# A software-pipelined attention and tree kernel: jobs of a batch at other slots

### What is the reference?

```python
def attn(x, w_qkv, w_o):                       # 16 heads of 8, 256 positions
    Q, K, V = einsum('bsm,qhkm->qbhsk', x, w_qkv)
    scores = where(causal, einsum('bhsk,bhtk->bhst', Q, K) / sqrt(8), -inf)
    o = einsum('bhst,bhtk->bhsk', softmax(scores), V)
    return einsum('bsd,md->bsm', heads_joined(o), w_o)

def ffn(x, Wq, routers, leaf_keys, leaf_values, Wout_w, Wout_b):
    gate = sigmoid((x @ Wq.T) @ routers.T)     # 255 nodes of a tree of depth 8
    for level in range(8):                     # products of the branch probabilities
        lp = lp * branch(gate, level)          # 256 leaves
    return (lp @ leaf_values) @ Wout_w.T + Wout_b

x = x + layernorm(attn(layernorm(x)))          # x is 32 x 256 x 128, float32
x = x + layernorm(ffn(layernorm(x)))
```

### Which lines change?

Almost every slot constant gets another value: the store of a batch stands at slot 83 in place of 98, with the jobs in between closer together. As the slots are taken modulo 12, the small jobs also meet other jobs in their slots. The code of the jobs, their order within a slot, their buffers and their waits stay as they were. The last step in the pipeline, `T_STORE // SLOTS`, becomes 6 in place of 8.

```diff
-J_QK, T_QK_REST, T_QK_MID, T_QK_LOW, T_SPILL, T_STACK = 11, 12, 13, 14, 16, 19
-J_V = 27
-T_MAX = 28
-T_MSPLIT = 38
-J_M, T_MROWS = 41, 42
-T_EXP = 46
-T_PV = (50, 53, 56, 59)
-T_ORAW = 60
-J_O = 64
-J_OT, J_Y = 66, 68
-T_LN2_STATS, T_LN2_NORM, T_X1 = 68, 70, 69
-T_LN3_STATS = 71
-J_X1T, J_Z = 72, 79
-T_TREE = 80
-J_LPT, J_RET = 86, 94
-T_LN4_STATS, T_LN4_NORM, T_OUT, T_STORE = 94, 96, 96, 98
+J_QK, T_QK_REST, T_QK_MID, T_QK_LOW, T_SPILL, T_STACK = 11, 12, 13, 14, 15, 17
+J_V = 18
+T_MAX = 26
+T_MSPLIT = 36
+J_M, T_MROWS = 39, 40
+T_EXP = 44
+T_PV = (49, 51, 55, 57)
+T_ORAW = 58
+J_O = 60
+J_OT, J_Y = 62, 64
+T_LN2_STATS, T_LN2_NORM, T_X1 = 64, 66, 65
+T_LN3_STATS = 67
+J_X1T, J_Z = 68, 70
+T_TREE = 71
+J_LPT, J_RET = 77, 79
+T_LN4_STATS, T_LN4_NORM, T_OUT, T_STORE = 79, 81, 81, 83
```

### What does the profiler show before the change?

One profiled execution on the slowest core, in us unless ns is written; L12 is line 12 of the kernel. 1 busy time (PEld: TensorE's weight loads), 2 busy tenths in 40 slices (PEclk: granted clock), 3 DMA queues, 4 the chain that ended last, 5 costly groups with the idle time before them and its releaser, 6 DMA issues.

```text
span 538.3 us, 23649 instructions
## 1 busy us (share of the span) xinstructions
PE 473.5 (88%) x9075; PEld 322.5 (60%) x9075; DVE 405.8 (75%) x1468; ACT 438.3 (81%) x1226; POOL 183.5 (34%) x402
## 2 busy tenths in 40 slices
PE   1458889999999999999999999999999999999953
PEld 1334555666666666666666666666666666666643
DVE  4247677888888888888888888888888888886231
ACT  1322778899999999999999999999999999988853
POOL 6100012244334443333333443344433333233352
PEclk9998899999999999999999999999999999999985
DMA  2033333333333333333333333333333333310000
GB/s 68 29 110 92 108 116 103 93 105 104 111 110 102 95 102 112 101 101 108 103 100 104 104 108 112 112 94 101 105 110 100 104 102 105 94 54 13 12 21 19
DMA packets 59586, 49.11 MB, mean 91 GB/s; under 512 B 11090, under 2 KB 53330, under 8 KB 59474
## 3 DMA queue, kind: packets, MB, share of 16 engines
q1 hardware_dynamic: 59474, 47.60, 29.7%
HBM read 30.02 MB, written 16.78 MB: 87 GB/s over the span
## 4 chain that ended last, share of the span: by engine, by line
PE 53%; DVE 24%; issue 9%; SPq 5%; ACT 3%; DMA 3%; POOL 2%; DVEq 0%; POOLq 0%; ACTq 0%
PE misc L780 21%; PE smax L780 12%; PE pvps L780 7%; DVE mx L730 5%; PE sexp L780 5%; DVE mx L737 4%; PE misc L910 2%; DVE mx L725 2%; DVE mx L733 2%; PE misc L874 2%; SPq L361 2%; DVE onorm L765 2%; SPq L364 2%; PE misc L926 2%; DVE stats L646 2%
## 5 line engine op out<-in xcount | busy, mean ns | idle before, releaser
L600 ACT ACTIVATE probs<-sexp 128x512 f32<-128x512 f32 x320 | 192.6, 606 | 10.3 <-PE sexp L780 4.7
L780 PE MATMUL smax<-kd,qs 48*64 48x256 bf16 (+3 forms) x2048 | 126.2, 234 | 0.0
L780 PE MATMUL sexp<-qs,kd 51*64 51x256 bf16 (+3 forms) x2048 | 123.4, 231 | 0.0
L725 DVE TENSOR_REDUCE mx<-smax 128x2 f32<-128x512 f32 x128 | 86.1, 672 | 20.8 <-PE smax L780 20.4
L730 DVE TENSOR_REDUCE mx<-smax 128x2 f32<-128x384 f32 x128 | 70.5, 551 | 38.3 <-PE smax L780 38.1
L780 PE MATMUL smax<-mask,identb 64*64 64x256 bf16 (+1 forms) x640 | 89.0, 275 | 11.1 <-DMA qs<-spill 6.1
L780 PE MATMUL pvps<-probs,vaug 128*32 128x256 f32 (+3 forms) x2048 | 96.1, 305 | 0.0
L404 POOL TENSOR_TENSOR rstd<-vare,neghalf 128x2 f32<-128x2 f32 x128 | 89.1, 696 | 10.0
L780 PE MATMUL sexp<-identb,mask 64*64 64x256 bf16 (+1 forms) x640 | 87.7, 271 | 0.7 <-ACT probs L600 0.7
L780 PEld LDWEIGHTS smax<-kd,qs 48*64 48x64 bf16 x2048 | 88.0, 109 | 0.4
L780 PEld LDWEIGHTS sexp<-qs,kd 51*64 51x64 bf16 x2048 | 86.0, 107 | 0.0
(11 more groups left out here) (106 smaller groups left out, 972.7 us busy)
## 6 DMA issues: line engine op xcount, KB each, us to landing
spill<-parts SPq DMA_DIRECT2D x32, 384.0 KB, 2.7
kd<-spill SPq DMA_DIRECT2D x64, 96.0 KB
qs<-spill SPq DMA_DIRECT2D x64, 96.0 KB
xin<-in_L_attn_x_dram SPq DMA_DIRECT2D x32, 128.0 KB, 2.5
kd<-spill SPq DMA_DIRECT2D x64, 64.0 KB
qs<-spill SPq DMA_DIRECT2D x64, 64.0 KB
out_dram<-outb SPq DMA_DIRECT2D x32, 128.0 KB, 1.9
kd<-spill SPq DMA_DIRECT2D x64, 32.0 KB
```

The source lines that it names most:

```text
L600: nc.scalar.activation(probs[b.two][:, n, :], sexp[n % 2][:, :], ACT.Exp, scale=float(DK) ** -0.5).then_inc(exp_done, 1)
L725: nc.vector.tensor_reduce(mx[b.two][:, first:first + 2, 3], S.rearrange("p (h t) -> p h t", h=2), AX_X, ALU.max).then_inc(max_done, 1)
L780: return nc.tensor.matmul(dst, lhsT, rhs, start=start, stop=stop, skip_group_check=True)
```

### How fast was the old version?

| what | value |
|---|---|
| median of three runs | 540.78 us |
| the profiled execution | 540.08 us |
| its span on the core | 538.3 us |
| TensorE busy | 473.5 us (88%) |
| ScalarE busy | 438.3 us (81%) |
| VectorE busy | 405.8 us (75%) |
| GpSimd busy | 183.5 us (34%) |
| TensorE, ScalarE, VectorE busy from 296 to 392 us | 92.37, 89.66, 81.78 of 96 us |

### What happened to the run time?

Run time went up by 28.4%.

The changed kernel took 698.18 us in the median (690.61 to 702.03), the kernel before 540.92 us beside it: a ratio of 1.284 (95% interval 1.278 to 1.290). The profiled execution took 690.61 us, its span was 688.8 us.

A forecast was written before the change was run, and what follows sets the result against it. ScalarE together with TensorE was taken to set the step of 14.52 us. About 30 full steps by 1.2 us add 36 us, 11 us are saved: 541 + 36 - 11 = 566 us, range 528 to 592 us.

The forecast's parts named there:

- About 11 us saved: Tail after the last matmuls on probabilities, plus a little from the start: 25 slots instead of 38 save 11 us.
- About 1.2 us more idle time a step on TensorE: VectorE's maximum, split and normalisation take 2.0 us after the scores; TensorE idles 1.2 us more a step, 36 us added.
- Waits perhaps 0.8 us; that roughly replaces the 0.8 us of before: ScalarE's second-norm scaling waits 0.8 us behind GpSimd's first norm, replacing its 0.8 us wait for the attention output's transposes.
- The other side: Buffers between TensorE and ScalarE hide both new waits, only the tail shrinks: 530 us; faster by over 0.5% had chance 0.25.

### Why was the prediction wrong?

The prediction had the direction and both places right, and the size far off: it gave 566 us with a range of 528 to 592 us, and 698.18 us were measured. Four steps of its sum failed: 11 us saved in the tail were nothing, the wait of TensorE for VectorE was 2.3 us a step and not 1.2 us, and a second wait and a lower clock of TensorE, each worth about 1.5 us a step, were not in the sum. By an estimate with 30 steps these are 11, 27, 42 and 51 us, which is about all of what it fell short by.

**The main cause.** The new slots put jobs that wait for each other behind one another on VectorE and on GpSimd; TensorE stands for 2.3 us and for 1.4 us in each step until these two serial chains are through, and its clock falls behind the waits. Steps went from 14.52 to 19.59 us. In a step at full clock the two waits make 3.7 us, where the kernel before waited 0.4 us, and that step is 3.5 us longer (18.01 us). With extra matmuls put into the two waits, the chains as they were and the clock at 1.00, the kernel took 644.59 us: of about 155 us added, 104 us are there at full clock, and 51 us are the low clock. The chains are shown by taking members of them away. With the second norm ahead of the first on GpSimd the kernel took 659.78 us; with VectorE's normalisation ahead of the maximum besides, 619.87 us; with one copy in place of the split's four operations on top of that, 589.1 us. In steps at full clock this is 18.0, 16.9, 16.5 and 16.0 us, against 14.5 us before.

**"About 11 us saved" in the tail: this term was zero.** The prediction said that the last matmuls on probabilities run at 504.27 us and that fewer slots leave a shorter tail. The last of them really start at 510.7 us, the row was that of an earlier group; and behind them the span runs on for 27.6 us in the kernel before and in the changed one. Here the empty slots cost nothing once the pipeline drained. The tail is the last batch's chain of jobs, which stayed the same chain, on a clock that falls to 0.50 in either kernel.

**"About 1.2 us more idle time a step on TensorE" for the normalisation: the right place, mis-sized.** TensorE waited 2.3 us, against 0.2 us before (1.4 us in six steps). The prediction began with the slot's maximum right behind the scores, 2.0 us in all. But VectorE still had the remainder of the queries and keys (0.68 us) and the reciprocal (0.35 us) in the same slot, so the maximum began at 349.12 us although the scores were done at about 348.3 us. A pile has to be summed from the first job that stands in that slot, not from the one the wait names.

**"Waits perhaps 0.8 us; that roughly replaces the 0.8 us of before": a wait of TensorE put at nothing.** GpSimd now takes the first norm ahead of the second; the prediction followed the late second norm to ScalarE and stopped there. ScalarE's wait was indeed 0.9 us a step. But behind its scaling come GpSimd's sum, for which VectorE waited 2.1 us and TensorE 1.4 us, ahead of the scores that feed everyone. And nothing was replaced: ScalarE's wait for the transposed output, 0.8 us before, grew to 2.2 us. With the second norm taken first, the full-clock step was 1.1 us shorter.

**The clock was not in the sum at all, and is its largest missing term.** In the changed kernel TensorE's granted clock fell from 0.97 to 0.50 behind a stretch of 2 us in which TensorE was busy for 0.12 us. Over 200 to 488 us it averaged 0.90, the kernel before had 1.00 there. The Trainium skill, "TensorE: Matmul & The Clock Gate", section "Terms", puts the loss at the throttled time times the share of clock pulses left out. With two levels, a mean of 0.90 means a fifth of the time at half clock, by that rule an estimate of 0.2 x 0.5 x 19.59 = 2.0 us a step; the run with extra matmuls measured 1.63 us, so the rule agrees in size here, a fifth too high.

**The other side, that the buffers hide the new waits, fell too.** Two buffers of scores do not help when the job that waits stands ahead of the next scores on TensorE's own queue.

**What stays open.** The repairs do not add up one by one: the normalisation ahead of the maximum changed nothing clear of noise alone (691.96 us), and took off 40 us beside the repaired norms. The traces suggest why, though no run was made for it. In the changed kernel GpSimd takes the first norm before it comes to the sum, and so waits for the first norm's statistics, which stand behind VectorE's jobs in whatever order these come (8.3 us of VectorE in the step at full clock, 8.5 us with the early normalisation), and with that edit alone the full-clock step was 18.2 us, no shorter. With the second norm first, the chain runs through the normalised output and ScalarE's squares instead, which the early normalisation brings forward: the full-clock step fell by 0.4 us, and the rest was clock. When the clock falls from step to step was not settled. Nor were the last 48 us between 589.1 us and the kernel before taken away: there TensorE still waits at four places in a step, 0.9 us for the normalised output, 0.4 us for a buffer of scores, 0.3 us each for the split and the sum, and no run removed these. That VectorE's tree levels, which now stand among the jobs of the pile, have a part in it was not tested.

### What carries over to other kernels?

In this pipeline of jobs at fixed slots the number of slots was not the cost; what counted is which jobs share a slot on one in-order engine, and how soon the bottleneck engine asks for the last of them. Before closing up slots, add for each wait of the bottleneck engine all that stands ahead of the result in its slot, on every engine that the result passes, and follow the chain until it comes back to the bottleneck. If it then stands still for a couple of microseconds once a step, price its clock too: here that was a third of the loss.

### What did the runs show of the hardware?

In the step shown of the changed kernel TensorE's granted clock fell from 0.97 to 0.50 behind a wait of 2.3 us. Of 15 steps with the same matmuls and much the same waits, 13 had a mean clock of 0.83 to 0.91 and two had 1.00. Matmuls that nobody reads, put into the waits, kept the clock at 1.00 over the middle and made the kernel 51 us faster though TensorE had 192 more matmuls to do. With the normalisation ahead of the maximum and the second norm first, where TensorE's longest waits in a step are 0.8 and 0.9 us, 12 of 17 steps ran at full clock and five at a mean of 0.82 to 0.90.
